# Two token blocks of a state-space layer's output projection and FFN run inside the next scan stage

## The edit

Blocks 2 and 3 of unit 1 leave unit 1's phase: it projects, norms and multiplies two blocks in place of four, with the same weights loaded and split as before. The two blocks join the four of unit 2 in unit 3's scan stage. A new table lays six blocks there, one in each 21 slots: two output projection steps in each of 8 slots, then the norm, the transposes, and two FFN steps in each of 4 slots. Before, a block had 32 slots, with one and two steps in turn. Semaphore counts follow the new numbers of blocks.

```diff
@@ -759,10 +758,49 @@
 LATE = UNITS - 2
 LAST = UNITS - 1
 STEPS = DT + KT
-OUT_AT = {2: (0,), 3: (1, 2), 4: (3,), 5: (4, 5), 6: (6,), 7: (7, 8), 9: (9, 10), 10: (11,), 11: (12, 13),
-          12: (14,), 13: (15,)}
-FFN_AT = {26: (16,), 27: (17, 18), 28: (19,), 29: (20, 21), 30: (22,), 31: (23,)}
-TURN_AT = 23
+MOVED = 2
+LATE_FROM = (1, 22, 43, 64, 85, 106)
+O_STEPS = (2, 2, 2, 2, 2, 2, 2, 2)
+TAKE_AT, STATS_AT, STD_AT, NORM_AT, TURN_AT, TURNED_AT = 10, 11, 13, 13, 14, 16
+FFN_FROM, F_STEPS, DONE_AT = 16, (2, 2, 2, 2), 22
+LATE_BLOCKS = [(LATE - 1, t) for t in range(4 - MOVED, 4)] + [(LATE, t) for t in range(4)]
+LATES = len(LATE_BLOCKS)
+
+
+def late_plan():
+
+    steps, at = {}, {}
+
+    def put(slot, name, b):
+        at.setdefault(slot, []).append((name, b))
+
+    for b, s0 in enumerate(LATE_FROM):
+        n = b * STEPS
+        for s, count in [(s0 + k, c) for k, c in enumerate(O_STEPS)] + \
+                        [(s0 + FFN_FROM + k, c) for k, c in enumerate(F_STEPS)]:
+            steps[s] = steps.get(s, ()) + tuple(range(n, n + count))
+            n += count
+        assert n == (b + 1) * STEPS
+        put(s0 + len(O_STEPS) - 1, "summed", b)
+        put(s0 + TAKE_AT, "take", b)
+        put(s0 + STATS_AT, "stats", b)
+        put(s0 + STD_AT, "std", b)
+        put(s0 + NORM_AT, "norm", b)
+        put(s0 + TURN_AT, "turn", b)
+        put(s0 + TURNED_AT, "turned", b)
+        put(s0 + FFN_FROM + len(F_STEPS) - 1, "ffn", b)
+        put(s0 + DONE_AT, "done", b)
+    return steps, at
+
+
+LATE_STEPS, LATE_EVENTS = late_plan()
+
+
+def blocks(K):
+
+    return range(4 - MOVED) if K == LATE - 1 else range(4)
...
@@ -983,12 +1021,23 @@
 
         def norms_late(K):
 
-            return 4 if K == LAST else 0
-
-        def late_steps(j):
-
-            found = [n for at_ in range(8) for n in OUT_AT.get(j % 4 * 8 + at_, ()) + FFN_AT.get(j % 4 * 8 + at_, ())]
-            return [j // 4 * STEPS + n for n in found]
+            return LATES if K == LAST else 0
+
+        def tiles_before(I):
+
+            return 4 * I - (MOVED if I >= LATE else 0)
+
+        def po_before(I):
+
+            return I * (DT - 1) + tiles_before(I)
+
+        def pf_before(I):
+
+            return I * (KT - 1) + tiles_before(I)
+
+        def late_events(slot, *names):
+
+            return [(name, b) for name, b in LATE_EVENTS.get(slot, ()) if name in names]
 
         def tiles(engine, body, first, last):
...
@@ -1099,48 +1148,49 @@
 
                     if tb:
                         sp.wait_ge(s_ltt, tb)
-                    sp.dma_start(ytb, y_dram[LATE * DT:(LATE + 1) * DT, :, tb * P:(tb + 1) * P]
+                    K, t = LATE_BLOCKS[tb]
+                    sp.dma_start(ytb, y_dram[K * DT:(K + 1) * DT, :, t * P:(t + 1) * P]
                                  .rearrange("j p t -> p j t")).then_inc(s_lty, 16)
 
                 def late_h(tb):
 
                     if tb:
                         sp.wait_ge(s_lts, tb * 16)
-                    sp.dma_start(Htb, rows(h_dram, LATE, tb)).then_inc(s_lth, 16)
+                    sp.dma_start(Htb, rows(h_dram, *LATE_BLOCKS[tb])).then_inc(s_lth, 16)
 
                 def late_out(tb):
 
                     sp.wait_ge(s_lt4, tb + 1)
-                    sp.dma_start(rows(out, LATE, tb), Htb).then_inc(s_lts, 16)
+                    sp.dma_start(rows(out, *LATE_BLOCKS[tb]), Htb).then_inc(s_lts, 16)
 
                 def last_transfers(j):
 
-                    m, tb, part = LAST * DT + j, j // 4, j % 4
-                    steps = late_steps(j)
+                    m = LAST * DT + j
                     if j < DT - 2:
                         sp.wait_ge(s_dl, m + 2)
                         sp.dma_start(w_dt[:], a["w_dt"][j + 2, :, :]).then_inc(s_wdt, 16)
-                    if part == 0 and tb:
-                        late_out(tb - 1)
-                        late_h(tb)
-                    if part == 3 and tb < 3:
-                        late_y(tb + 1)
-                    for n in steps[:len(steps) // 2]:
-                        late_w(2 * n + HALVES)
-                        late_w(2 * n + HALVES + 1)
-                    if j:
-                        sp.wait_ge(s_y, m)
-                        sp.dma_start(y_dram[m - 1, :, :], u[:, j - 1, :]).then_inc(s_ys[1 - j % 2], 16)
-                        if j < DT - 1:
-                            gate_load(LAST, j + 1, 1 - j % 2)
-                    for n in steps[len(steps) // 2:]:
-                        late_w(2 * n + HALVES)
-                        late_w(2 * n + HALVES + 1)
+                    for at_ in range(8):
+                        slot = j * 8 + at_
+                        for _, b in late_events(slot, "done"):
+                            late_out(b)
+                            if b + 1 < LATES:
+                                late_h(b + 1)
+                        for n in LATE_STEPS.get(slot, ()):
+                            late_w(2 * n + HALVES)
+                            late_w(2 * n + HALVES + 1)
+                        for _, b in late_events(slot, "turn"):
+                            if b + 1 < LATES:
+                                late_y(b + 1)
+                        if at_ == 4 and j:
+                            sp.wait_ge(s_y, m)
+                            sp.dma_start(y_dram[m - 1, :, :], u[:, j - 1, :]).then_inc(s_ys[1 - j % 2], 16)
+                            if j < DT - 1:
+                                gate_load(LAST, j + 1, 1 - j % 2)
 
                 if K == LAST:
                     for j in range(DT):
                         last_transfers(j)
-                    late_out(3)
+                    late_out(LATES - 1)
                 else:
...
@@ -1383,7 +1433,7 @@
                     pe.wait_ge(s_yt, K * DT + 1)
                 for n in range(2 * NS):
                     if n == 1 and K and K < LAST:
-                        pe.wait_ge(s_h4, (K - 1) * 4 + 2)
+                        pe.wait_ge(s_h4, tiles_before(K - 1) + 2)
                     if n == 3:
                         dt_product(K, 0)
                     if n >= 3:
...
@@ -1419,19 +1469,20 @@
 
                 def late_work(j, at_):
 
-                    tb, slot = j // 4, j % 4 * 8 + at_
-                    for n in OUT_AT.get(slot, ()) + FFN_AT.get(slot, ()):
-                        late_step(tb * STEPS + n)
-                    if slot == max(OUT_AT):
-                        pe.wait_ge(s_lth, 16 * (tb + 1))
-                        late_residual(s_lto)
-                    if slot == TURN_AT:
-                        pe.wait_ge(s_ltx, tb + 1)
-                        for k in range(KT):
-                            ins = nc.tensor.transpose(sums[:, P * k:P * k + P], Xtb[:, P * k:P * k + P], ident[:])
-                        ins.then_inc(s_ltt, 1)
-                    if slot == max(FFN_AT):
-                        late_residual(s_ltf)
+                    slot = j * 8 + at_
+                    for n in LATE_STEPS.get(slot, ()):
+                        late_step(n)
+                    for name, b in late_events(slot, "summed", "turn", "ffn"):
+                        if name == "summed":
+                            pe.wait_ge(s_lth, 16 * (b + 1))
+                            late_residual(s_lto)
+                        elif name == "turn":
+                            pe.wait_ge(s_ltx, b + 1)
+                            for k in range(KT):
+                                ins = nc.tensor.transpose(sums[:, P * k:P * k + P], Xtb[:, P * k:P * k + P], ident[:])
+                            ins.then_inc(s_ltt, 1)
+                        else:
+                            late_residual(s_ltf)
 
                 def y_sums(j, par, half, early, last, K=K, more=more):
 
...
 
-                def split_products(parts, w, first, last, done, order, free=None):
-
-                    for t in order if last else range(4):
+                def split_products(parts, w, first, last, done, order, free=None, K=K):
+
+                    for t in [t for t in (order if last else range(4)) if t in blocks(K)]:
                         if free:
                             free(t)
                         xh_, xl_ = parts(t)
...
+
+                    if pair in order:
+                        pe.wait_ge(s_h3, tiles_before(I) + order.index(pair) + 1)
+
                 if more:
-                    pe.wait_ge(s_h3, I * 4 + 1)
+                    summed(3)
+                    if 3 not in order:
+                        pe.wait_ge(s_sg, (K + 2) * DT + 1)
                     dt_b_c(K + 1, 0, DT // 2)
                     for t in range(2):
-                        pe.wait_ge(s_h3, I * 4 + t + 2)
+                        summed(N_PAIR[t])
                         transposes(N_PAIR[t], Hu[t], x0 + t + 1)
                     dt_b_c(K + 1, DT // 2, DT)
-                    pe.wait_ge(s_h3, I * 4 + 4)
+                    summed(N_PAIR[2])
                     transposes(N_PAIR[2], Hu[2], x0 + 3)
```

(127 more changed lines are left out.)

16 lines of the change are left out of this document (9 added, 7 removed).

## The program it belongs to

```python
def _L1_attn_ref(hidden_states, W_in, ...):
    proj = hidden_states @ W_in.T
    u, gate = jnp.split(proj, 2, axis=-1)
    ...                                  # causal convolution of 4 taps
    u = jax.nn.silu(jnp.transpose(x, (0, 2, 1)) + conv_b)
    ssm_p = u @ Wx.T
    dt, Bm, Cm = jnp.split(ssm_p, [R, R + N], axis=-1)
    ...                                  # rms norms
    delta = jax.nn.softplus(dt @ Wdt.T + dt_bias)
    def step(state, xs):
        d_t, B_t, C_t, u_t = xs
        dA = jnp.exp(d_t[..., None] * A)
        state = dA * state + (d_t * u_t)[..., None] * B_t[:, None, :]
        y_t = jnp.einsum('bdn,bn->bd', state, C_t)
        return (state, y_t)
    ...
    y = jnp.swapaxes(ys, 0, 1) + u * D_param
    y = y * jax.nn.silu(gate)
    return y @ W_out.T
...
h = h + _L1_attn_ref(_layernorm(h, axis=-1), ...)
h = h + _L1_ffn_ref(_layernorm(h, axis=-1), L1_ffn_ternary, L1_ffn_scales)   # x @ (ternary * scales).T
```

## Where the time went without the edit

| | before |
|---|---|
| time, median of 3 runs | 3387.99 us (3387.76 to 3389.27) |
| profiled execution | 3383.23 us, span 3381.4 us |
| TensorE busy | 3001.3 us (89%) |
| VectorE busy | 2485.6 us (74%) |
| ScalarE busy | 1624.2 us (48%) |
| GpSimd busy | 1918.8 us (57%) |
| mean granted TensorE clock | 0.957 |

### Profiler output for the unedited kernel

The page is one execution under the profiler, slowest core; times in us unless marked ns, Lnnn a source line. Parts: engine busy times, 40 slices in busy tenths (PEclk is TensorE's granted clock), DMA queues, the critical chain, the costliest instruction groups (busy, mean ns, idle before and its releaser), DMA issues.

```text
span 3381.4 us, 32670 instructions
## 1 busy us (share of the span) xinstructions
PE 3001.3 (89%) x9564; PEld 1764.1 (52%) x9564; DVE 2485.6 (74%) x2615; ACT 1624.2 (48%) x2939; POOL 1918.8 (57%) x978
## 2 busy tenths in 40 slices
PE   2699999899799999988999999889999888888788
PEld 1344444587455555864555557645555433333376
DVE  2546544344799997459999965599999499999835
ACT  1331422244577775235666642367777354544322
POOL 6133230000699995008999940199999289898700
PEclk9899999999899999998999999989999999899898
DMA  8423411397022223531222234212222334344252
GB/s 223 75 63 69 89 42 44 134 330 270 22 102 104 104 104 112 201 143 49 100 104 104 104 125 173 103 60 102 104 105 104 110 111 143 110 151 152 76 180 91
DMA packets 139946, 396.31 MB, mean 117 GB/s; under 512 B 15750, under 2 KB 31680, under 8 KB 127424
## 3 DMA queue, kind: packets, MB, share of 16 engines
q1 hardware_dynamic: 130624, 361.45, 30.4%
q0 software_dynamic: 9216, 33.56, 5.0%
HBM read 306.87 MB, written 88.08 MB: 117 GB/s over the span
## 4 chain that ended last, share of the span: by engine, by line
PE 23%; DVE 17%; POOL 9%; issue 8%; ACT 2%; DMA 1%; POOLq 0%; DVEq 0%; SPq 0%; ACTq 0%
DVE l_ps L1994 12%; PE l_ps L1486 12%; POOL l_dBu L1261 6%; DVE l_g L2008 4%; PE l_ps L1456 3%; PE l_ps L1410 3%; PE l_ps L1304 3%; PE l_ps L1367 1%; PE l_ps L1318 1%; POOL l_g L1245 1%; DMA l_w_out_rows<-in_w_out 1%; ACT l_ps L1740 1%; POOL l_s L1253 1%; POOL l_s L1279 0%; ACT L1747 0%
## 5 line engine op out<-in xcount | busy, mean ns | idle before, releaser
L1994 DVE TENSOR_TENSOR_SCAN l_ps<-l_ps,l_dBu 128x512 f32<-128x512 f32 x1024 | 1197.2, 1214 | 20.2 <-ACT l_ps L1740 12.3
L1261 POOL TENSOR_TENSOR l_dBu<-l_s,l_rep 128x2048 f32<-128x2048 f32 x256 | 1168.3, 4564 | 12.8 <-DVE l_ps L1994 12.3
L1456 PE MATMUL l_ps<-l_g,l_ident 128*128 128x512 f32 x1536 | 779.8, 633 | 179.3 <-DVE l_g L2008 178.4
L1740 ACT ACTIVATE l_ps<-l_s,l_cols 128x512 f32<-128x512 f32 x1024 | 684.7, 684 | 395.4 <-DVE l_g L2008 365.0
L2008 DVE TENSOR_TENSOR l_g<-l_ps,l_rep 128x1024 f32<-128x1024 f32 x512 | 626.6, 1224 | 36.6 <-DVE l_ps L1994 0.5
L1318 PE MATMUL l_ps<-l_Th,l_w_in_parts 128*128 128x512 f32 x1536 | 591.9, 442 | 0.1
L1456 PEld LDWEIGHTS l_ps<-l_g,l_ident 128*128 128x128 f32 x1536 | 296.5, 199 | 517.9 <-issue 282.9
L1253 POOL TENSOR_TENSOR l_s<-l_s,shared 128x512 f32<-128x512 f32 x64 | 81.6, 1275 | 647.2 <-DVE l_rep L1969 414.2
L1318 PEld LDWEIGHTS l_ps<-l_Th,l_w_in_parts 128*128 128x128 f32 x1536 | 288.6, 188 | 133.5 <-issue 78.7
L1245 POOL TENSOR_TENSOR l_g<-l_g 128x512 f32<-128x512 f32 x256 | 326.4, 1275 | 36.0 <-DVE l_g L2008 26.8
L1318 PE MATMUL l_ps<-l_Tl,l_w_in_parts 128*128 128x512 f32 x768 | 300.3, 391 | 0.0
(11 more groups left out here) (245 smaller groups left out, 4155.3 us busy)
## 6 DMA issues: line engine op xcount, KB each, us to landing
l_w_in_parts<-w_in_split SPq DMA_DIRECT2D x96, 1024.0 KB, 5.0
l_ring<-in_w_out SPq DMA_DIRECT2D x128, 256.0 KB, 3.1
l_w_out_rows<-in_w_out SPq DMA_DIRECT2D x48, 512.0 KB, 3.7
l_ring<-in_w_in SPq DMA_DIRECT2D x32, 512.0 KB, 5.4
w_in_split<-l_wh SPq DMA_DIRECT2D x32, 512.0 KB, 5.7
w_in_split<-l_wl SPq DMA_DIRECT2D x32, 512.0 KB, 6.8
gates<-l_sg_new SPq DMA_DIRECT2D x64, 256.0 KB, 2.0
l_sg_old<-gates SPq DMA_DIRECT2D x64, 256.0 KB, 2.7
```

The costliest lines, as they stand in the source:

```text
L1261: nc.gpsimd.tensor_tensor(dBu[:, q % 2, :, :], du[:, par, :].unsqueeze(1).to_broadcast([P, 4, BANK]), rep[:, 4 * q:4 * q + 4, :], ALU.mult)\
L1456: ins = nc.tensor.matmul(ps[:, YB, :], ident[:], g[:, p % 4, n, :], start=(at_ == 0 and n == 0), stop=False)
L1740: nc.scalar.activation(ps[:, HB + n % 4, :], delta[:, par, :], ACT.Exp, scale=column(j, A_0 + n))\
L1994: nc.vector.tensor_tensor_scan(ps[:, HB + n % 4, :], ps[:, HB + n % 4, :], dBu[:, (n // 4) % 2, n % 4, :], 0.0, ALU.mult, ALU.add)\
```

## On the chip

Slower: a run takes 0.91% more time than it did.

| | before | after |
|---|---|---|
| time, median | 3387.88 us (3384.56 to 3389.27, 4 runs) | 3416.87 us (3415.56 to 3419.03, 4 runs) |
| profiled span | 3381.4 us | 3417.2 us |
| ratio after / before | | 1.0091, 95% interval 1.0079 to 1.0103 |

The change makes the kernel 29.0 us slower, 0.9%.

The account below looks back on a forecast made before the run. The prediction took a transfer, copy and subtraction loop to bound unit 1's phase once TensorE's products halve, and TensorE's work plus stalls unit 3's stage: 51 us longer less 35 back, 16 slower, 3404 us, range 3372 to 3440.

Parts of the forecast that it names:

- The bound in unit 1's phase: Unit 1's phase: TensorE sets the pace, halved products could give back 61 us, but only 35 come back, norms included.
- a loop of transfer, copies and subtractions: Unit 1's output projection: transfer, two ACT copies, two DVE subtractions take about 8.5 us for two steps, 4.2 a step.
- The sum: Unit 1's phase: 14 × 1.2 + 8 × 1.9 = 32 us, with 3 for the norms: 35 back.
- The 61 us: Unit 1's phase: what TensorE could give back at about 2.8 us a step, 14 × 2.7 + 8 × 2.85.
- TensorE's added work: Unit 3's scan stage: two more late blocks, some 49 us each, make 397 + 98 = 495 us in 470.
- TensorE's idle time in unit 3's stage: Unit 3's scan stage: late y sums make DVE wait, TensorE idles in the slots between; stage about 521 us, 51 longer.
- the stall: Unit 3's scan stage: 6 us for each of six blocks above TensorE's 495 us, 36 in all.
- The granted clock: Unit 3's scan stage: a clock that rises with a busier TensorE takes about 10 us off.
- dense slots, eight in a row: Unit 3's scan stage: two late steps and three y products take TensorE 5.1 us against DVE's slot of 3.6 us.

## Looking back

### Why the prediction had the direction right and the stage too short

**The outcome and its main cause.** The change takes the kernel from 3387.9 to 3416.9 us. In the profiles unit 1's phase gives back 38.7 us, and unit 3's scan stage takes 72.9 us more. The main cause of that is TensorE's time for late blocks (those of units 1 and 2 done in unit 3's scan stage) that are laid densely and follow each other closely: the FFN slots of one block and the projection slots of the next are twelve slots of two late steps each, with one slot without between them. TensorE needs for 24 late steps of 1.72 us 41 us, and with the y sums of thirteen slots (three instructions each, 1.3 us) 58 us; with the residual and step-size products among them one such stretch took it 65 us, while VectorE would pass thirteen slots in 47 us. The lateness of the y sums outlasts what four g buffers can bridge, and VectorE waits, directly and through ScalarE, 79 us in the stage, against 13 before. With the columns of 22 of each late block's 24 steps halved, and the same instructions, transfers and semaphores, the kernel took 3348.3 us, 69 less than the change, and the stage was 67 of its 73 us shorter. With only four late blocks, the kernel took 3394.4 us when they lay 32 slots apart and 3421.5 us at 21 slots, for the same work.

**The bound in unit 1's phase: right.** The prediction said that TensorE ruled there, that halving its work would make it 61 us faster, but that a loop of transfer, copies and subtractions would keep about half. It forecast 35 us back and 38.7 came; with the blocks left out altogether the whole kernel became 36.3 us faster. The output projection gave 19.6 us (from the phase's start to its last product 111.8 before, 92.2 after; 17 were forecast). The FFN steps went from 5.7 to 3.49 us (3.6 were forecast), the chain of scaling on VectorE, copy on ScalarE and subtraction on VectorE, each waiting for the last; the eight gave 18 us, where 15 were forecast. The sum put the saving of a step lower than its own step times give (1.2 us in place of 5.5 - 4.2 in the projection, 1.9 in place of 5.7 - 3.6 in the FFN); with these it would have said 38. The 61 us stayed on paper because a second bound lay close below the first.

**TensorE's added work: right.** 98 us were forecast from 0.463 us an instruction, less 10 for a higher clock, 88; the stage's TensorE time rose by 92.5 us, from 414.3 to 506.8.

**TensorE's idle time in unit 3's stage: the step that was mis-sized.** The prediction forecast 51 us more for the stage, and 72.9 came; the sum was +16 and the result +29. By the medians the arrival costs 65.8: with the two blocks taken out of unit 1's phase and computed nowhere the kernel took 3351.1 us. The term that was too small is the stall: the prediction put 6 us of TensorE idling for each block above TensorE's own work, 36 in all. In the part of the stage that it looked at, TensorE's work was 487 us, where 397 + 98 - 10 = 485 were forecast, and its idle time 53.6, 9 a block, not 36. That part left out 28 us at the start of the stage, in which TensorE waits for the first tile; they are the same before and after, and drop out of the difference. In the whole stage the idle time fell only from 82 to 62 us.

**Why more idle time.** The idle time arises in the slots between a block's projection and its FFN, where its sum is copied, normalised and transposed: in one such stretch TensorE was busy for 9.75 of 21 us, while the 70 us behind it were TensorE's without a gap. There was nothing to do ahead for it, since the late block has one sum buffer and one copy of its inputs, and the next block's products wait for the block before. So the picture is not one engine at its limit for the whole stage but two limits in turn, VectorE in the light slots and TensorE in the dense ones, and the stage pays the larger of each.

**The granted clock: about as forecast.** The prediction took 10 us off for a clock that would rise with a busier TensorE. The stage's mean went from 0.91 to 0.93. A late instruction took 0.462 us of TensorE before (173.7 us for 376) and 0.453 after (261.2 for 576), one of the y sums 0.556 and 0.549 (209.2 and 206.3 for 376); an estimate from these is 8 us less TensorE time. It is held in the 92.5 us above and didn't help where VectorE was the limit. In the dense stretch the clock was 0.99, in the light stretches ahead of and behind it 0.72 and 0.76, between the two levels of 1.2 and 2.4 GHz. The Trainium skill, TensorE: Matmul & The Clock Gate, section What's actually happening, has it that the throttled state is the default and that activity releases it; the trace agrees, as the low clocks stand where TensorE idled for 11 and 5 of 21 us.

**What the stall was made of.** The prediction spoke of dense slots, eight in a row, as if they cost by themselves. They do, and the distance between blocks costs as much again. In VectorE's waits for decays and g buffers, with four late blocks: 12.8 us before, 32.9 with the dense table at 32 slots, 53.0 with it at 21 slots. In the kernel's time the first step is 7 us by the medians and the second 27, in large part because the norm instruction, which GpSimd's work can hold up, took 9.7, 4.2 and 9.7 us in the three. With a block 21 slots ahead the block at slot 106 cost 17.5 us, with one 32 slots ahead 10.3, with the same table and the same 1.87 us for its norm. Spreading the projection over ten slots in place of eight brought 10.3 us back with all six blocks in place; 6.3 us of that are VectorE's waits, and the norm instruction took 6.5 us less.

**Not explained.** The change's first late block has no block ahead of it, and yet costs 17.1 us above the plain slots, where the first of four close blocks, with the same table but from slot 10 and not 1, cost 9.1. 4.3 us of the difference are its norm, which took 5.04 us and not 0.79; where the other 4 us come from, so early in the stage, stays open.

**Not separated.** How the 79 us of waiting divide between the g buffers and ScalarE's place in program order is seen only by who came last: 33 and 46 us. That both start from TensorE is shown by the halved columns (1 and 13 us, as before the change); how much a different place for ScalarE's copies would save with TensorE's work unchanged was not tried.

### What to carry to other kernels

When work is moved under another engine's stage, compare the two engines' times over the densest stretch that the buffers between them can bridge, and not over the whole stage: here an engine with 62 us of idle time in 569 still held the stage up. Leave light slots behind each burst, as many as it takes to catch up: for four bursts, making them dense and bringing them from 32 to 21 slots apart each added 20 us to the other engine's waits. When two layouts differ by 10 us, look at the busy times too and not only at the waits: here one instruction of the norm moved the comparison by 5.5 to 6.5 us. And before halving the busiest engine's work in a phase, price the loop of transfer, copy and split that lies under it: here it kept some 22 of the 61 us.

### What the runs showed of the hardware

The norm of one block, a tensor_scalar on 128x1024 in SBUF, is one instruction whose time depends on GpSimd. In the phases, where GpSimd is idle, it took 0.76 to 0.81 us (ten times the same operation at another line). In unit 3's stage after it took 1.0 to 5.04 us, six times; with four late blocks 32 slots apart three of the four took 0.79. The longest, and GpSimd's instruction beside it (timeline, start us, us):

```profile
2747.22 5.04 DVE L2052 TENSOR_SCALAR l_xT<-l_xT,l_mv,l_rstd 128x1024 f32<-128x1024 f32 x1
```

```profile
2747.20 4.51 POOL L1311 TENSOR_TENSOR l_dBu<-l_s,l_rep 128x2048 f32<-128x2048 f32 x1
```

GpSimd's began 0.02 us earlier and ended at 2751.71; VectorE's ended 0.55 us later, so it seems to have stood still until GpSimd was nearly or wholly done (the instruction takes about 0.8 us by itself), and its waiting is booked as busy time. The norm of 2.94 us in the same stage, and those of 3.18 and 4.89 us with four blocks 21 slots apart, met the same GpSimd instruction and ended 0.54 to 0.55 us behind it too. The Trainium skill, SBUF — State Buffer, section Who interferes with whom, states that a VectorE instruction in a 2-port mode (it names tensor_scalar) and GpSimd take a shared port pair in turn, each for its whole instruction; these rows agree. The two bn_stats of the same block, 1.2 us above a plain slot, did not vary in that way. For the change this is small, as the norms on VectorE, statistics included, take 3.9 us a block before and 3.8 after; between layouts it is not, as the same instruction took 1.06 us on average with the dense blocks 32 slots apart and 2.41 with them 21 slots apart.
